# Layer 1 projections and first expert layer as three float32r products, weight rests by adding DMAs, one output product on GpSimd

## The chip, the cores and the metric

One Trainium2 chip, all 8 cores, one program on each. Each core computes one block of 128 positions for both sequences. The metric is the device time of the slowest core, in microseconds (us). TensorE is the matrix engine (PE in the profile, its weight loads PEld), VectorE is DVE, ScalarE is ACT, GpSimd is POOL, SyncE is SP.

## The reference, cut to what matters

Two layers are applied to x (2 sequences, 1024 positions, width 128). Each layer normalises x, computes an attention result s and a feed-forward result g, and returns x + s * silu(g).

Layer 0 is softmax attention with rotary embedding and a feed-forward net whose operands are quantised to a 4-bit grid. Layer 1 is this:

```python
qkvb = (h @ w_qkvb.T).reshape(slen, bsz, N_HEAD, 3 * D_HEAD + 1)   # h: normalised x, 128 wide; 16 heads of 64
q, k, v, beta = jnp.split(qkvb, [D_HEAD, 2 * D_HEAD, 3 * D_HEAD], axis=-1)
beta = sigmoid(beta); q = elu(q) + 1; k = elu(k) + 1        # then each divided by its sum over the head
...                                                        # delta-rule memory over the length of the "sequence"
attn = layer_norm(h + layer_out @ w_o.T, ln_g, ln_b)

router_probs = softmax(h @ Wr + br)                        # 4 experts, the best 2 of them kept
h1 = gelu(einsum('bsd,edf->bsef', h, W1) + b1)             # 128 -> 512 in each of 4 experts
expert_out = einsum('bsef,efd->bsed', h1, W2) + b2
out = sum over the chosen experts of expert_out * their share
```

In layer 1 the recurrence runs over the first axis of x, which has length 2. So it unrolls by hand into products of the features of "sequence" 0 and "sequence" 1 (t = 0 and 1 below), and the result of each head is a value vector times a coefficient: output 0 is v(0) times coefficient 0, output 1 is v(0) times coefficient 2 plus v(1) times coefficient 1.

## The kernel before, in words

Nothing is tiled over cores beyond the block of 128 positions. Every engine has its own program, written out by hand, and the order of instructions in it is the order of the file. Nothing plans or reorders. Engines meet at semaphores, each with a count.

**Loads.** SP issues most loads at the start, in this order: x, the gate and up weights, half of the rotary table, the down weights, WB (the layer 1 projection weights, 3092 columns: 1024 for q, 1024 for k, 1024 for v, 20 for beta and router), W1 (first expert layer, 2048 columns), ROWS, B1, B2, W2 (second expert layer), WO (output weights). GpSimd issues no DMA. Its program is short: constants, `rstd` of layer 0 (L266), two rotary sums (L273, L275), `rstd1[t]`, the inverse deviation of each sequence before layer 1 (L280, a power, which waits for the variance `ve1`), four feature products of 1024 columns (L285), and `rstd2` at the end (L294).

**Layer 0** takes the first 43 us. On ScalarE there are: the transposed query copy (L352), the size of the down weights (L324), the copies of the transposed gate and up weights (L356), `gate(0)` (L364), and the exponentials of the scores (L368).

**Layer 1.** When VectorE has `x1n[t]` (L715, needs `rstd1[t]`), TensorE transposes it (L1027), ScalarE copies it to `x1T[t]` (L395), and the projections run, each a float32 product of 128x128 with 512 columns (L1039). TensorE's order is: q(0) first half, `down(1)` (the last product of layer 0 for sequence 1, L1021), q(0) second half, k(0), v(0) first half, transpose of x1n(1), v(0) second half, q(1), k(1), the 20 small columns (L1077), v(1). The normalised row of sequence 1 hangs on `down(1)`: ScalarE's tanh of it (L390), then VectorE's chain L698 to L711, GpSimd's L280, VectorE's L715. For each of the four q and k results ScalarE runs `relu` (L423) and `exp` (L427), VectorE forms the feature (L744) and sums it (L748), and GpSimd multiplies pairs of features (L285), which VectorE reduces (L752).

**Experts.** `moe` runs over 16 slices f of 128 hidden columns. In a slice it issues `mlp1(f)`, a product with 256 columns (L1088), ScalarE applies gelu (L454), and from slice 5 on a quarter of an earlier expert's second layer (`mlp2`, four products of 128 columns, L1098) follows each `mlp1`. The accumulators for experts are in PSUM (`R1`). VectorE meanwhile works out the coefficients `cc`, then `weigh`s the values by them (L755): output 0 into `OV[:, 0]`, the first part of output 1 into `OX`, its second into `OV[:, 1]`, and adds (L843). Router shares `gw` are ready at L833. After the experts TensorE transposes the head outputs (L1116), ScalarE copies them (L447), and TensorE multiplies by WO (L1123); VectorE adds up the experts (L849), and the last layer norm follows (L863 to L881).

A float32 matmul shows up as two MATMUL records and two LDWEIGHTS records in the trace; a transpose as one of each.

Of the kernel before, what the change touches and what calls it, by code (L numbers as in the profile page):

```python
# [7 lines left out]
P = 128  # L8
# [21 lines left out]
def recurrent_d2_kernel(nc, x, w_attn0, w_gate_up, w_down, rope, w_qkvb, w_o, rows, w1, b1, w2, b2, out):  # L30
    fp32 = mybir.dt.float32
    ALU = mybir.AluOpType
    ACT = mybir.ActivationFunctionType
# [8 lines left out]
    with ctx:  # L42
# [26 lines left out]
        WDT = sb("WDT", [P, 3, D])  # L69
        WB = sb("WB", [P, NB])  # L70
        W1 = sb("W1", [P, EXPERTS * FF1])
        WO = sb("WO", [P, HD // P, D])
# [44 lines left out]
        x1n = sb("x1n", [P, SEQS, D])  # L117
        x1T = sb("x1T", [P, SEQS, P])

# [21 lines left out]
        cc = sb("cc", [P, 10, HEADS])  # L141
        OX = sb("OX", [P, HD])
        OV = WB[:, 0:2 * HD].rearrange("p (t c) -> p t c", t=SEQS)
        OT = XNT
# [24 lines left out]
        DOWN = (YY[:, 0:D], HH[:, 512:512 + D])  # L169
        X1T_SLOTS = (R0[:, 0:P], HH[:, 2 * P:3 * P])  # L170
        SM = R0[:, 768:768 + SEQS * SMALL].rearrange("p (t c) -> p t c", t=SEQS)
# [30 lines left out]
        x1_ready, var1_ready, rstd1_ready, x1n_ready = sem("x1_ready"), sem("var1_ready"), sem("rstd1_ready"), sem("x1n_ready")  # L202
        x1T_done, x1T_ready = sem("x1T_done"), sem("x1T_ready")
# [46 lines left out]
        def _(pool):  # L250
# [51 lines left out]
        def _(act):  # L302
# [164 lines left out]
        def _(dve):  # L467
# [249 lines left out]


            k0 = ffn_gated(0)
            need(k0)  # L720
# [91 lines left out]
            need(k9)  # L812
            k0 = mark(v.tensor_tensor(cc[:, 0, :], cc[:, 9, :], nd[:, 0, :], ALU.mult))
            need(k3)
            k5 = mark(v.tensor_tensor(cc[:, 5, :], cc[:, 4, :], cc[:, 3, :], ALU.mult))
            need(k0)
# [93 lines left out]
        def _(pe):  # L910
# [167 lines left out]
            last.then_inc(small_done, 1)
# [58 lines left out]
            moe(NF, NF + 1)  # L1137
            pe.wait_ge(gwT_copied, 1)
# [56 lines left out]
```

## Time and profile before

| what | value |
|---|---|
| median of 2 runs | 84.85 us (84.22 to 85.48) |
| the profiled execution | 84.36 us, span of its slowest core (core 6) 82.6 us |
| spans of the 8 cores | 79.9 to 82.6 us |
| mean granted TensorE clock of the cores | 0.924 to 0.970 |
| busy, share of the span | TensorE 82%, VectorE 78%, ScalarE 51%, GpSimd 23% |

The span runs from the first to the last instruction of core 6; 1.76 us of the profiled execution lie around it. Views are all of core 6. The granted clock is 1.00 in every stretch from 20 us on.

### The profile page before, as it was taken

What the parts mean: (1) busy time and instruction counts of PE and PEld (TensorE: products, weight loads), DVE (VectorE), ACT (ScalarE), POOL (GpSimd) and SP (SyncE); (2) the same over time, 40 slices, a digit from 0 to 9 for tenths busy, and PEclk for the clock granted to TensorE, in tenths of its full rate; (3) what the DMA queues carried; (4) which work ended last, traced back from release to release, by engine and by line L of the source; (5) the groups of instructions that cost most, each with busy time, mean ns of one, the idle gap of its engine ahead of it and who ended that gap; (6) DMA issues with size and microseconds to landing.
All of it is one profiled execution on the core that took longest, in us unless ns stands there. A gap on an engine that the chain in (4) does not pass through costs nothing.

```text
span 82.6 us, 1070 instructions; the slowest of 8 cores (79.9 to 82.6 us)
## 1 busy us (share of the span) xinstructions
PE 67.5 (82%) x337; PEld 47.7 (58%) x337; DVE 64.6 (78%) x190; ACT 41.7 (51%) x90; POOL 18.8 (23%) x25
## 2 busy tenths in 40 slices
PE   2970507998999799996879999996999999999900
PEld 2960306672444444784766543443699998999800
DVE  0029994499999998999672469967999999997970
ACT  0600590379722322996813497799955546156000
POOL 4004536070000000000040020478995000000140
PEclk9999555559999999999999999999999999999999
DMA  0989999998999700000000000000000000000011
GB/s 18 208 110 210 317 282 312 320 352 223 333 345 295 259 18 0 0 4 0 0 0 0 0 0 0 0 0 0 0 8 0 0 0 0 0 4 0 0 32 32
DMA packets 3485, 7.60 MB, mean 92 GB/s; under 512 B 404, under 2 KB 920, under 8 KB 3352
## 3 DMA queue, kind: packets, MB, share of 16 engines
q1 hardware_dynamic: 2776, 6.10, 26.9%
q10 hardware_dynamic: 704, 1.44, 5.1%
q8 instruction: 2, 0.03, 0.2%
q14 instruction: 3, 0.02, 0.1%
HBM read 7.41 MB, written 0.13 MB: 91 GB/s over the span
## 4 chain that ended last, share of the span: by engine, by line
PE 48%; DVE 17%; DMA 14%; ACT 12%; issue 3%; POOL 2%; ACTq 1%; POOLq 1%; DVEq 0%
DMA WA<-in_w_attn 14%; PE R L1098 9%; PE HH L1088 6%; PE R L1039 4%; ACT XN_ROPE L427 3%; PE HH L940 3%; ACT XNT L447 3%; PE R L929 2%; ACT XN_ROPE L423 2%; DVE smax L628 2%; PE R L934 2%; PE R L963 2%; PE HH L1039 2%; PE R L964 2%; PE YY L1039 2%
## 5 line engine op out<-in xcount | busy, mean ns | idle before, releaser
L285 POOL TENSOR_TENSOR PRT<-KCS 128x1024 f32<-128x1024 f32 x4 | 9.3, 2354 | 5.0 <-DVE KCS L744 5.0
L1098 PEld LDWEIGHTS R<-W,hT 128*128 128x128 f32 x64 | 8.9, 191 | 1.0 <-ACT hT L454 0.4
L1098 PE MATMUL R<-W,hT 128*128 128x128 f32 x64 | 9.4, 278 | 0.0
L454 ACT ACTIVATE hT<-HH,B 128x256 f32<-128x256 f32 x14 | 6.2, 476 | 4.4 <-PE HH L1088 2.6
L1088 PE MATMUL HH<-x1T,W 128*128 128x256 f32 x28 | 8.2, 387 | 0.2 <-DVE KCS L744 0.2
L280 POOL TENSOR_TENSOR rstd<-ve,minus_half 128x1 f32<-128x1 f32 x2 | 1.4, 702 | 29.3 <-DVE ve L711 29.3
L315 ACT ACTIVATE XN_ROPE<-X,nmr,rstd 128x128 f32<-128x128 f32 x14 | 5.8, 483 | 4.4 <-DVE nmr L504 4.4
L486 DVE BATCH_NORM_STATS2 st<-X 128x6 f32<-128x128 f32 x16 | 3.5, 276 | 5.7 <-DMA X<-in_x 5.7
L1039 PE MATMUL R<-WB,x1T 128*128 128x512 f32 x16 | 7.6, 598 | 0.0
L929 PE MATMUL R<-ident,XN_ROPE 128*128 128x128 f32 x16 | 4.5, 401 | 3.6 <-DVE XN_ROPE L507 3.2
L929 PEld LDWEIGHTS R<-ident,XN_ROPE 128*128 128x128 f32 x16 | 3.0, 198 | 5.7 <-DVE XN_ROPE L507 3.4
L266 POOL TENSOR_TENSOR rstd<-ve,minus_half 128x4 f32<-128x4 f32 x4 | 4.3, 1065 | 8.5 <-DVE ve L499 8.5
L918 PE MATMUL YY<-ident 128*128 128x128 f32 x22 | 4.3, 379 | 1.5 <-POOL ident L256 1.5
L1088 PEld LDWEIGHTS HH<-x1T,W 128*128 128x128 f32 x28 | 4.3, 190 | 1.4 <-issue 1.0
L320 ACT ACTIVATE XNT<-R 128x512 f32<-128x512 f32 x4 | 2.4, 597 | 5.1 <-PE R L929 5.1
L918 PEld LDWEIGHTS YY<-ident 128*128 128x128 f32 x22 | 4.0, 207 | 1.5 <-POOL ident L256 1.5
L748 DVE TENSOR_REDUCE fs<-KCS 128x16 f32<-128x1024 f32 x4 | 4.8, 1214 | 0.1
L294 POOL TENSOR_TENSOR rstd<-ve,minus_half 128x1 f32<-128x1 f32 x2 | 1.2, 587 | 15.9 <-DVE ve L874 15.9
L752 DVE TENSOR_REDUCE dots<-PRT 128x16 f32<-128x1024 f32 x4 | 4.6, 1196 | 0.0
L940 PE MATMUL HH<-XNT,WA 128*128 128x256 f32 x4 | 2.1, 674 | 2.7 <-DMA WA<-in_w_attn 2.7
L427 ACT ACTIVATE XN_ROPE<-XN_ROPE 128x1024 f32<-128x1024 f32 x4 | 4.2, 1057 | 0.1
L1039 PEld LDWEIGHTS R<-WB,x1T 128*128 128x128 f32 x16 | 2.8, 190 | 2.4 <-issue 1.9
(224 smaller groups left out, 156.9 us busy)
## 6 DMA issues: line engine op xcount, KB each, us to landing
WB<-in_w_qkvb SPq DMA_DIRECT2D x1, 1546.0 KB, 17.6
W<-in_w SPq DMA_DIRECT2D x1, 1024.0 KB, 18.9
X<-in_x SPq DMA_DIRECT2D x2, 256.0 KB, 6.2
X<-in_x ACTq DMA_DIRECT2D x2, 256.0 KB, 6.4
XN_ROPE<-in_rope SPq DMA_DIRECT2D x1, 512.0 KB, 13.4
XN_ROPE<-in_rope ACTq DMA_DIRECT2D x1, 512.0 KB, 14.2
WO<-in_w_o SPq DMA_DIRECT2D x1, 512.0 KB, 17.9
WGU<-in_w_gate_up SPq DMA_DIRECT2D x1, 384.0 KB, 10.5
```

The source lines that it names most:

```text
L285: gp.tensor_tensor(PD[:, n, :], F[:, f0, :], F[:, f1, :], ALU.mult).then_inc(prod_ready, 1)
L315: sc.activation(XN[:, i, t, :], X[:, i, t, :], ACT.Identity, bias=nmr[:, col:col + 1], scale=rstd[:, col:col + 1]).then_inc(xn_act, 1)
L427: sc.activation(EX[:, n, :], EX[:, n, :], ACT.Exp, scale=-1.0).then_inc(qk_exp, 1)
L454: sc.activation(hT[:, f % 8, :], H[f], ACT.Gelu, bias=B1[:, f:f + 1]).then_inc(hT_ready, 1)
L748: return mark(v.tensor_reduce(fs[:, n, :], by_head(F[:, n, :]), axis=X_AX, op=ALU.add))
L752: return mark(v.tensor_reduce(dots[:, n, :], by_head(PD[:, n, :]), axis=X_AX, op=ALU.add))
L918: tr(YY[:, 512:512 + P], ident[:, :], ident[:, :])
L929: last = tr(XT_SLOTS[n][:, (2 * t + i) * P:(2 * t + i + 1) * P], XN[:, 2 * n + i, t, :], ident[:, :])
L940: last = mm(HH[:, m * 256:m * 256 + 256], WA[:, m, :], XNT[:, :, 0, :], start=True, stop=True)
L1039: return mm(R[:, m * 512:m * 512 + 512], x1T[:, t, :], WB[:, col + m * 512:col + m * 512 + 512], start=True, stop=True)
L1088: mm(H[f], W1[:, f * P:(f + 1) * P], x1T[:, :, :].rearrange("p t k -> p (t k)"), start=True, stop=True).then_inc(mlp1_done, 1)
L1098: last = mm(y, hT[:, f % 8, t * P:(t + 1) * P], W2[:, f, :], start=f == ex * FT, stop=f == (ex + 1) * FT - 1)
```

## The change

The two weight matrices are loaded as before, but into WB_RAW and W1_RAW. For each weight there are now a high part, rounded to float32r and with its sign turned, and a low part, the rest.

- The high parts are made by ScalarE in four instructions: three of 1024, 1024 and 1044 columns of WB, after `copy xqT` and ahead of `size_w_down`, and one of 2048 columns of W1, after `gate(0)`.
- The rests are made by DMAs that GpSimd issues: four adding DMAs (`add_high`, RAW + HIGH into RAW), then four DMAs that write the sum as float32r (`low_part`). Each waits for its predecessor. They stand in GpSimd's program after the rotary sums and ahead of `rstd1`.
- `x1T` has three parts: minus high and high by ScalarE (two copies for one), and the rest by VectorE (`low_x1T`, one instruction for each sequence).
- Every projection and every `mlp1` is three float32r products into the same accumulator, in place of one float32 product. `down(1)` comes after all of q(0). The wait for the loads becomes a wait for the rests.
- Output 0 is multiplied by GpSimd in two halves of 512 columns, from a copy `V0` that ScalarE makes in two halves after gelu 6 and 7. VectorE's first `weigh` is gone. `OX` and `V0` lie in W1_RAW.
- Two more slices of `moe` are issued ahead of the transposes of the router shares.

```diff
+            def add_high(n, RAW, HIGH, c0, c1):
+                pool.wait_ge(high_ready, n + 1)
+                gp.dma_start(out=RAW[:, c0:c1], in_=HIGH[:, c0:c1].bitcast(fp32), accum_op=ALU.add).then_inc(low_summed[n], 16)
+
+            def low_part(n, W, RAW, c0, c1):
+                pool.wait_ge(low_summed[n], 16)
+                gp.dma_start(out=W[:, c0:c1], in_=RAW[:, c0:c1]).then_inc(low_ready[n], 16)
+
+            add_high(0, WB_RAW, WB_HIGH, 0, HD)
+            add_high(1, WB_RAW, WB_HIGH, HD, 2 * HD)
+            low_part(0, WB, WB_RAW, 0, HD)
+            add_high(2, WB_RAW, WB_HIGH, 2 * HD, NB)
+            low_part(1, WB, WB_RAW, HD, 2 * HD)
+            add_high(3, W1_RAW, W1_HIGH, 0, EXPERTS * FF1)
+            low_part(2, WB, WB_RAW, 2 * HD, NB)
+            low_part(3, W1, W1_RAW, 0, EXPERTS * FF1)
 ...
             for t in range(SEQS):
                 pool.wait_ge(var1_ready, t + 1)
                 gp.tensor_tensor(rstd1[:, t:t + 1], ve1[:, t:t + 1], minus_half[:, 0:1], ALU.pow).then_inc(rstd1_ready, 1)
 ...
+            pool.wait_ge(v0_copied, 2)
+            pool.wait_ge(gates_ready, 1)
+            for half in range(2):
+                gp.tensor_tensor(by_head(OV[:, 0, half * 512:half * 512 + 512]), by_head(V0[:, half * 512:half * 512 + 512]),
+                                 cc[:, 0, half * 8:half * 8 + 8].unsqueeze(2).broadcast_to([P, HEADS // 2, DH]), ALU.mult).then_inc(o0_ready, 1)
 ...
+            def high_part(RAW, HIGH, c0, c1):
+                return sc.activation(HIGH[:, c0:c1], RAW[:, c0:c1], ACT.Copy, scale=-1.0)
+
+            act.wait_ge(wb_in, 16)
+            high_part(WB_RAW, WB_HIGH, 0, HD).then_inc(high_ready, 1)
+            high_part(WB_RAW, WB_HIGH, HD, 2 * HD).then_inc(high_ready, 1)
+            high_part(WB_RAW, WB_HIGH, 2 * HD, NB).then_inc(high_ready, 1)
             size_w_down()
 ...
-                sc.activation(x1T[:, t, :], X1T_SLOTS[t], ACT.Copy).then_inc(x1T_ready, 1)
+                sc.activation(x1T[:, 0, t, :], X1T_SLOTS[t], ACT.Copy, scale=-1.0).then_inc(x1T_high, 1)
+                sc.activation(x1T[:, 1, t, :], X1T_SLOTS[t], ACT.Copy).then_inc(x1T_high, 1)
 
             gate(0)
+            act.wait_ge(w1_in, 16)
+            high_part(W1_RAW, W1_HIGH, 0, EXPERTS * FF1).then_inc(high_ready, 1)
 ...
                 sc.activation(hT[:, f % 8, :], H[f], ACT.Gelu, bias=B1[:, f:f + 1]).then_inc(hT_ready, 1)
+                if f in (6, 7):
+                    act.wait_ge(low_ready[3], 16)
+                    act.wait_ge(v_done, 1)
+                    sc.activation(V0[:, f % 2 * 512:f % 2 * 512 + 512], V_SLOTS[0][:, f % 2 * 512:f % 2 * 512 + 512], ACT.Copy).then_inc(v0_copied, 1)
 ...
+            def low_x1T(t):
+                dve.wait_ge(x1T_high, 2 * t + 2)
+                v.scalar_tensor_tensor(x1T[:, 2, t, :], X1T_SLOTS[t], -1.0, x1T[:, 1, t, :].bitcast(fp32), ALU.mult, ALU.add).then_inc(x1T_low, 1)
 ...
             times(q_h, 1, sg[:, 1, :], sg[:, 1, :], b[1]).then_inc(hq_ready, 1)
+            low_x1T(0)
 ...
             features(0)
+            low_x1T(1)
             s0 = sum_features(0)
 ...
-            dve.wait_ge(v_done, 1)
-            weigh(OV[:, 0, :], V_SLOTS[0][:, :], 0).then_inc(o0_ready, 1)
 ...
-            k = mark(weigh(OX[:, :], V_SLOTS[0][:, :], 2))
+            dve.wait_ge(v0_copied, 2)
+            k = mark(weigh(OX, V_SLOTS[0][:, :], 2))
 ...
+            def project(t, col, R, m, part):
+                W = WB if part == 1 else WB_HIGH
+                return mm(R[:, m * 512:m * 512 + 512], x1T[:, part, t, :], W[:, col + m * 512:col + m * 512 + 512],
+                          start=part == 0, stop=part == 2)
+
+            def project_both(t, col, R):
+                for part in range(3):
+                    if part == 2:
+                        pe.wait_ge(x1T_low, t + 1)
+                    for m in range(2):
+                        last = project(t, col, R, m, part)
+                return last
 ...
-            project(0, 0, QK_SLOTS[0], 0)
+            pe.wait_ge(low_ready[0], 16)
+            pe.wait_ge(x1T_high, 2)
+            project_both(0, 0, QK_SLOTS[0]).then_inc(qk_done, 1)
             down(1)
 ...
-                mm(H[f], W1[:, f * P:(f + 1) * P], x1T[:, :, :].rearrange("p t k -> p (t k)"),
-                   start=True, stop=True).then_inc(mlp1_done, 1)
+                for part in range(3):
+                    W = W1 if part == 1 else W1_HIGH
+                    last = mm(H[f], W[:, f * P:(f + 1) * P], x1T[:, part, :, :].rearrange("p t k -> p (t k)"),
+                              start=part == 0, stop=part == 2)
+                last.then_inc(mlp1_done, 1)
 ...
-            pe.wait_ge(w1_in, 16)
+            pe.wait_ge(low_ready[3], 16)
             moe(0, FT + 1)
```

## Rows read from the trace of the kernel before

**Rows 1.** First line of the page.

```profile
span 82.6 us, 1070 instructions; the slowest of 8 cores (79.9 to 82.6 us)
```

**Rows 2.** Chain of waits in order of time: start us, length us, what.

```profile
42.13 0.85 POOL rstd L280
...
45.32 0.71 PE HH L1021 x6
...
50.43 1.73 PE HH L1039 x4
...
52.19 1.03 ACT XN_ROPE L423
...
68.05 0.44 PE R L1098 x4
68.49 0.43 PE HH L1088 x2
...
72.74 0.45 PE HH L1116 x4
...
73.21 2.07 ACT XNT L447 x4
```

**Rows 3.** Costliest groups of the page, weight loads of the second expert layer.

```profile
L1098 PEld LDWEIGHTS R<-W,hT 128*128 128x128 f32 x64 | 8.9, 191 | 1.0 <-ACT hT L454 0.4
```

**Rows 4.** Timeline of ScalarE: start us, length, line, what, idle before it.

```profile
23.35 0.38 ACT L352 ACTIVATE xqT<-YY 128x256 f32<-128x256 f32 x1 [0.54 <-PE YY L955]
26.28 0.50 ACT L324 ACTIVATE q_d_size<-WD 128x352 f32<-128x352 f32 x1 [2.54 <-DVE WD L522]
...
29.45 0.46 ACT L364 ACTIVATE tg<-YY 128x352 f32<-128x352 f32 x1 [1.54 <-PE YY L975]
32.49 0.69 ACT L368 ACTIVATE PRT<-R,nmax 128x512 f32<-128x512 f32 x1 [2.57 <-DVE nmax L632]
...
50.00 1.06 ACT L427 ACTIVATE XN_ROPE<-XN_ROPE 128x1024 f32<-128x1024 f32 x1
```

**Rows 5.** Timeline of SP's queue, issue of the two weight loads.

```profile
3.97 1.89 SPq L236 DMA_DIRECT2D WB<-in_w_qkvb  x1
5.91 0.63 SPq L237 DMA_DIRECT2D W<-in_w  x1
```

**Rows 6.** DMA view: what, queue, KB each, median us from issue to landing.

```profile
WB<-in_w_qkvb SPq DMA_DIRECT2D x1, 1546.0 KB, 17.6
W<-in_w SPq DMA_DIRECT2D x1, 1024.0 KB, 18.9
...
out_dram<-QP SPq DMA_DIRECT2D x2, 64.0 KB, 1.5
```

**Rows 7.** Stretches: busy by engine, then clock, DMA share, GB/s moved.

```profile
24.00:26.00 2.00, 2.00 (x6) 0.95 (x5) 2.00 (x4) 0.00 (x0) 0.00 (x0) 1.00 1.08 316
26.00:28.00 2.00, 1.40 (x9) 0.73 (x7) 2.00 (x5) 1.31 (x3) 0.00 (x0) 1.00 0.98 307
28.00:30.00 2.00, 2.00 (x6) 1.13 (x7) 2.00 (x5) 0.46 (x1) 0.00 (x0) 1.00 0.24 93
```

**Rows 8.** Timeline of VectorE, start of layer 1.

```profile
48.78 0.34 DVE L715 TENSOR_SCALAR x1n<-x,mv,rstd 128x128 f32<-128x128 f32 x1 [0.68 <-POOL rstd L280]
49.06 1.23 DVE L744 SCALAR_TENSOR_TENSOR KCS<-R,XN_ROPE 128x1024 f32<-128x1024 f32 x1
```

**Rows 9.** Timeline of VectorE, coefficients and value products.

```profile
67.05 1.22 DVE L755 TENSOR_TENSOR WB<-YY,cc 128x1024 f32<-128x1024 f32 x1
68.19 0.16 DVE L820 SCALAR_TENSOR_TENSOR wsel<-rank,lexp 128x8 f32<-128x8 f32 x1
...
71.43 1.29 DVE L843 TENSOR_TENSOR WB<-WB,OX 128x512 f32<-128x512 f32 x2
72.64 2.54 DVE L849 SCALAR_TENSOR_TENSOR mo<-R,gw,mo 128x128 f32<-128x128 f32 x8
```

**Rows 10.** Timeline of GpSimd, feature products.

```profile
56.11 6.99 POOL L285 TENSOR_TENSOR PRT<-KCS 128x1024 f32<-128x1024 f32 x3 [1.00 <-DVE KCS L744]
```

More of the change, by code:

```diff
@@ L31, in recurrent_d2_kernel @@
     fp32 = mybir.dt.float32
+    f32r = mybir.dt.float32r
     ALU = mybir.AluOpType
@@ L69, in recurrent_d2_kernel @@
         WDT = sb("WDT", [P, 3, D])
-        WB = sb("WB", [P, NB])
-        W1 = sb("W1", [P, EXPERTS * FF1])
+        WB_RAW = sb("WB_RAW", [P, NB])
+        WB = sb("WB", [P, NB], f32r)
+        WB_HIGH = sb("WB_HIGH", [P, NB], f32r)
+        W1_RAW = sb("W1_RAW", [P, EXPERTS * FF1])
+        W1 = sb("W1", [P, EXPERTS * FF1], f32r)
+        W1_HIGH = sb("W1_HIGH", [P, EXPERTS * FF1], f32r)
         WO = sb("WO", [P, HD // P, D])
@@ L117, in recurrent_d2_kernel @@
         x1n = sb("x1n", [P, SEQS, D])
-        x1T = sb("x1T", [P, SEQS, P])
+        x1T = sb("x1T", [P, 3, SEQS, P], f32r)
         tb = sb("tb", [P, SEQS, HEADS])
@@ L141, in recurrent_d2_kernel @@
         cc = sb("cc", [P, 10, HEADS])
-        OX = sb("OX", [P, HD])
-        OV = WB[:, 0:2 * HD].rearrange("p (t c) -> p t c", t=SEQS)
+        OX, V0 = W1_RAW[:, 0:HD], W1_RAW[:, HD:2 * HD]
+        OV = WB_RAW[:, 0:2 * HD].rearrange("p (t c) -> p t c", t=SEQS)
         OT = XNT
@@ L169, in recurrent_d2_kernel @@
         DOWN = (YY[:, 0:D], HH[:, 512:512 + D])
-        X1T_SLOTS = (R0[:, 0:P], HH[:, 2 * P:3 * P])
+        X1T_SLOTS = (R0[:, 0:P], HH[:, 6 * P:7 * P])
         SM = R0[:, 768:768 + SEQS * SMALL].rearrange("p (t c) -> p t c", t=SEQS)
@@ L180, in recurrent_d2_kernel @@
         rope_in = [sem(f"rope_in{h}") for h in range(2)]
+        high_ready = sem("high_ready")
+        low_summed, low_ready = ([sem(f"{name}{n}") for n in range(4)] for name in ("low_summed", "low_ready"))
         wb_in, w1_in, b1_in, w2_in = sem("wb_in"), sem("w1_in"), sem("b1_in"), sem("w2_in")
@@ L208, in recurrent_d2_kernel @@
         v_done = sem("v_done")
+        v0_copied = sem("v0_copied")
         o0_ready, v1_read, o1_ready = sem("o0_ready"), sem("v1_read"), sem("o1_ready")
@@ L812, in _ @@
             need(k9)
-            k0 = mark(v.tensor_tensor(cc[:, 0, :], cc[:, 9, :], nd[:, 0, :], ALU.mult))
+            v.tensor_tensor(cc[:, 0, :], cc[:, 9, :], nd[:, 0, :], ALU.mult)
             need(k3)
             k5 = mark(v.tensor_tensor(cc[:, 5, :], cc[:, 4, :], cc[:, 3, :], ALU.mult))
-            need(k0)
-            dve.wait_ge(v_done, 1)
-            weigh(OV[:, 0, :], V_SLOTS[0][:, :], 0).then_inc(o0_ready, 1)
             dve.wait_ge(lexp_ready, 2)
@@ L831, in _ @@
             k2 = mark(v.tensor_tensor(cc[:, 2, :], cc[:, 7, :], cc[:, 8, :], ALU.mult))
+            need(k2)
             need(k)
@@ L1035, in transpose_w_down, with project_half @@
                 last.then_inc(wdT_done, 1)
-            def project(t, col, R, m):
-                return mm(R[:, m * 512:m * 512 + 512], x1T[:, t, :], WB[:, col + m * 512:col + m * 512 + 512], start=True, stop=True)
+            def project(t, col, R, m, part):
[9 more added lines that the diff above has]
+                return last
+            def project_half(t, col, R, m):
+                for part in range(3):
+                    if part == 2:
+                        pe.wait_ge(x1T_low, t + 1)
+                    last = project(t, col, R, m, part)
+                return last
             transpose_p(0, 0)
@@ L1054, in _ @@
             transpose_hidden(1)
-            pe.wait_ge(wb_in, 16)
-            pe.wait_ge(x1T_ready, 1)
-            project(0, 0, QK_SLOTS[0], 0)
+            pe.wait_ge(low_ready[0], 16)
+            pe.wait_ge(x1T_high, 2)
+            project_both(0, 0, QK_SLOTS[0]).then_inc(qk_done, 1)
             down(1)
-            project(0, 0, QK_SLOTS[0], 1).then_inc(qk_done, 1)
-            project(0, HD, QK_SLOTS[1], 0)
-            project(0, HD, QK_SLOTS[1], 1).then_inc(qk_done, 1)
+            pe.wait_ge(low_ready[1], 16)
+            project_both(0, HD, QK_SLOTS[1]).then_inc(qk_done, 1)
             def values(t, half):
-                return project(t, 2 * HD, V_SLOTS[t], half)
+                return project_half(t, 2 * HD, V_SLOTS[t], half)
+            pe.wait_ge(low_ready[2], 16)
             values(0, 0)
@@ L1068, in _ @@
             values(0, 1).then_inc(v_done, 1)
-            pe.wait_ge(x1T_ready, 2)
-            project(1, 0, QK_SLOTS[2], 0)
-            project(1, 0, QK_SLOTS[2], 1).then_inc(qk_done, 1)
+            pe.wait_ge(x1T_high, 4)
+            project_half(1, 0, QK_SLOTS[2], 0)
+            project_half(1, 0, QK_SLOTS[2], 1).then_inc(qk_done, 1)
             pe.wait_ge(feat_ready, 1)
-            project(1, HD, QK_SLOTS[3], 0)
-            project(1, HD, QK_SLOTS[3], 1).then_inc(qk_done, 1)
+            project_both(1, HD, QK_SLOTS[3]).then_inc(qk_done, 1)
             pe.wait_ge(feat_ready, 2)
             for t in range(SEQS):
-                last = mm(SM[:, t, :], x1T[:, t, :], WB[:, 3 * HD:], start=True, stop=True)
+                for part in range(3):
+                    W = WB if part == 1 else WB_HIGH
+                    last = mm(SM[:, t, :], x1T[:, part, t, :], W[:, 3 * HD:], start=part == 0, stop=part == 2)
             last.then_inc(small_done, 1)
@@ L1087, in mlp1 @@
                     pe.wait_ge(hT_ready, f - 3 if f < 6 else f - 1)
-                mm(H[f], W1[:, f * P:(f + 1) * P], x1T[:, :, :].rearrange("p t k -> p (t k)"),
-                   start=True, stop=True).then_inc(mlp1_done, 1)
+                for part in range(3):
+                    W = W1 if part == 1 else W1_HIGH
+                    last = mm(H[f], W[:, f * P:(f + 1) * P], x1T[:, part, :, :].rearrange("p t k -> p (t k)"),
+                              start=part == 0, stop=part == 2)
+                last.then_inc(mlp1_done, 1)
             def mlp2(ex, quarter):
@@ L1129, in _ @@
             moe(FT + 1, NF)
+            moe(NF, NF + 2)
             pe.wait_ge(gates_ready, 1)
@@ L1136, in _ @@
             last.then_inc(gwT_done, 1)
-            moe(NF, NF + 1)
+            moe(NF + 2, NF + 4)
             pe.wait_ge(gwT_copied, 1)
@@ L1142, in _ @@
             last.then_inc(bias_done, 1)
-            moe(NF + 1, NF + FT + 1)
+            moe(NF + 4, NF + FT + 1)
             pe.wait_ge(bias_copied, 1)
```

12 lines of the change are left out of this document (4 added, 8 removed).

## The prediction

> **What bounds the kernel now.** I read the page first, then the chain of waits, then the timelines around each edit. The profiled execution took 84.36 us around a span of 82.6 [rows 1]; the sum below is made against 84.36. The median of the two runs shown is 84.85, 0.5 above it.
>
> The chain shows three stretches that the change touches [rows 2]. At 42.13 it passes through GpSimd: `rstd1` of sequence 0, on which all of layer 1 waits. From 44 to 52 it is TensorE, projection behind projection (four records in 1.73 us, so 0.86 us for one float32 product of 512 columns), and at 52.19 it hands over to ScalarE's `relu` and `exp`. From 60 to 72.74 it is TensorE again: 0.43 us for an `mlp1`, 0.44 for the four records of a quarter of `mlp2`, no gap. Then come the transposes and ScalarE's copies. VectorE runs a second chain beside the experts: it is free for the expert sums at 72.64 [rows 9], 0.1 us before TensorE's 72.74. So a gain in the expert stage must come on both engines.
>
> **A float32r product.** No row has one. A float32 product is two records; one for 256 columns takes 0.43 / 2 = 0.215 us [rows 2]. Upper bound for a float32r product: the same 0.215 (one record at that pace), three for 0.64, worse than 0.43. Lower bound: the granted clock is 1.00 [rows 7], which is 2.4 GHz, and a column can't pass in less than a cycle, so 256 / 2.4 = 0.107, three for 0.32. I take the lower one: each float32 record takes two cycles for a column (512 columns in 0.43 us), and both records together make the full precision; one reduced product has less to do than either. The weight loads, 190 ns each [rows 3], could bound it, but four records of `mlp2` with a load each pass in 0.44 [rows 2], 0.11 for load and matmul, so a load hides behind 0.107.
> The Trainium skill, FP8 and Floating Point Precision, section TensorE Precision Notes, says that true float32 makes four passes and reduced precision reads the number truncated; by that a float32r product is a quarter of 0.43 or 0.86, the value just taken.
>
> **ScalarE's high parts.** A copy of 1024 columns within SBUF is nearest to the `exp` of the same size, 1.06 us, about 1.0 from start to start [rows 4]. WB lands at 3.97 + 17.6 = 21.6 [rows 5, 6], W1 at 5.91 + 18.9 = 24.8. After the copy at 23.35 ScalarE is idle for 2.54 us until 26.28 [rows 4]; three parts of WB end at about 26.7 and push the size of the down weights by 0.4, which VectorE, busy till 28 [rows 7], does not yet need. The W1 part, 2.0 us, fits in the 2.57 us ahead of 32.49 [rows 4]. Cost 0; without that cover it would be 5 us.
>
> **The rests: eight DMAs on a queue that `rstd1` stands in.** This decides the case. `rstd1` stands behind all eight issues in GpSimd's order, and the last (`low_part(3)`) waits for the last adding DMA to land. So everything but the lows 2 and 3 must be through the DMA engines before 42.13 less an issue. The work in front of it:
> - Start: first high part done at 24.7. (The fourth, at 31.9, is there before its add's turn.)
> - Loads still under way: (26 - 24.7) x 316 + 2 x 307 + 2 x 93 GB/s = 1.21 MB [rows 7], 3.8 us at 316 GB/s, where the DMA share says that the engines are full.
> - Adds: 2570 KB = 2.63 MB [rows 6]. Lower bound: they move like loads, 316 GB/s, 8.3 us. Upper bound: every byte crosses three times (two reads, one write) one after the other, 25 us.
> - Lows 0 and 1: 1.05 MB, 3.3 us at 316.
> - Landing and last issue: the small store lands 1.5 us after its issue [rows 6], and an issue takes 0.6 to 1.9 us [rows 5], say 0.9: 1.5 (of which 0.9 is issue) leaves 0.6, and 0.9.
> Fast end: 24.7 + 3.8 + 8.3 + 3.3 + 0.6 + 0.9 = 41.6, 0.5 us ahead of 42.13: no delay. Slow end: 58.3, 16 late. I take the fast end, as the nearest row is the loads', and those come out of HBM, which eight cores read at once, while these stay in SBUF. It is a weak choice: 0.5 us is used up when the adds run below 300 GB/s.
> The Trainium skill, Collectives: The Full Stack, section The bandwidth ceiling, says that an add in a DMA takes two source reads, and measured 32.35 GB/s for the adding phase against 62.28 for the copying one. By that the adds take 1.93 times 8.3, 7.7 us more, and `rstd1` is 7.2 late. That is the first rival.
> WB's rests 0 to 2 are asked for at 44, 46 and 48, W1's at 56; in the fast case each has landed by 43 and 47.
>
> **Projections.** Of 12 products 0.86 becomes 0.645, 2.6 us off TensorE. Little of that arrives. `down(1)` (45.32 in [rows 2]) now stands behind both halves of q(0): copies of `x1T` 0.15 later, 6 x 0.215 = 1.29 instead of 0.86, so it starts 0.4 later, and so does `x1n` of sequence 1 (48.78 [rows 8]), at 49.2. TensorE has k(0) and half of v(0) done at 48.4 and waits there for it. Then the transpose, half of v(0) 0.65, q(1) 1.29, with its last part waiting for `low_x1T(1)`, which is behind the feature of 1.23 us [rows 8]: 49.5 + 1.25 + 0.35 = 51.1. q(1) ends at 52.1, where it ended before (52.16). From there ScalarE and VectorE set the pace. Gain 0, between -0.4 and +0.4.
>
> **Experts.** The gelus start where they did. From slice 6 to 15 each `mlp1` is 0.107 us shorter: 10 x 0.107 = 1.07 us. ScalarE's two copies of V0 (some 0.5 each, as 512 columns against 1.0 for 1024) fit: a slice takes TensorE 0.32 + 0.44 = 0.77 us and ScalarE only a gelu of 0.43, so 0.34 of every slice is idle, and the 1.0 us is made up within three slices, while `mlp2` works on hidden columns of four slices before. VectorE loses one `weigh`, 68.19 - 67.05 = 1.14 [rows 9]. GpSimd's product, two halves of 1.17 (6.99 / 3 = 2.33 for 1024 columns [rows 10]), starts when the shares are ready, near 67.8, and ends at 70.2; TensorE asks for it at 71.7. Both chains give: the gain is the smaller, 1.07. The tail behind it, transposes, copies (2.07) and WO products, moves with it unchanged. If the V0 cover went, GpSimd's 2.3 us would stand ahead of the transposes, less the 1.5 in hand.
>
> **Sum:** 84.36 - 1.07 + 0 + 0 = 83.3 us, 1.3% under the profiled execution and 1.8% under the median.
>
> **Rivals.**
> 1. *The rests are late.* Place: `rstd1` of sequence 0, behind `low_part(3)` on GpSimd. Price: what the adds need above 8.8 us, all of it on the path. For: the fast end has 0.5 us in hand, and reading two operands per byte is more work than a load. Against: SBUF to SBUF, GpSimd idle for 24 us there. At 250 GB/s 10.5 us, 1.7 late: 85.0. At 200 GB/s 13.2, 4.4 late: 87.7. At half the loads' pace 16.6, 7.8 late: 91.1. Slower by 2% (86.5) means 3.2 late, adds below 219 GB/s.
> 2. *The gain doesn't reach the end.* VectorE's adds [rows 9] and GpSimd's product run side by side and slow each other, or the gelus, not TensorE, set the pace of the slices. For: the two chains were only 0.1 apart before. Against: both have room in the rows. VectorE free at 72.6 and the end at 84.3, as before.
> 3. *float32r is no cheaper for a product than a record.* `mlp1` +0.21 x 16 = 3.4, projections +5.2 of TensorE, of which the 52.16 takes some 3.5: 91. A milder form: each product waits for its own load of 190 ns [rows 3], `mlp1` 0.57 instead of 0.43, 16 x 0.14 = 2.2: 86.6.
>
> **Chances.** Forecast 0.46. Rival 1 0.36 (up to 3.2 late 0.16, over it 0.20). Rival 2 0.10. Rival 3 0.08. A measurement here tells 2% from no change: 83.15 and 86.55 around the median. The forecast of 83.3 lies just inside the first bound, and the gain of up to 0.4 on the projections would carry it over, so its 0.46 is split: 0.22 faster, 0.24 no change. Faster 0.22; within 2% 0.24 + 0.16 + 0.10 = 0.50; slower 0.20 + 0.08 = 0.28. The range starts at 82.4: 0.4 gained on the projections gives 82.9, and runs of one kernel have lain up to 0.6 from their median; 0.03 is below it. It ends at 88.0, adds at 200 GB/s and a little; 0.12 is above it (slower adds, and the 91 of rival 3). The forecast's own range is 82.4 to 84.0.
>
> **What would show it.** The adds: their time from issue to landing, and the start of `rstd1` L280's line against VectorE's variance: a wait on a DMA ahead of it is rival 1. A float32r MATMUL of 256 columns at a pace of 0.107, and 0.77 us for a slice of `moe`. ScalarE's size of the down weights at 26.7. q(1) done at 52.1 and the wait for `x1n(1)` near 48.4. End of the experts on TensorE 71.7, VectorE's expert sums from 71.5. Wrong it would be above all by the pace of an adding DMA, of which the trace of before has none, and by whatever a queue of GpSimd's own adds at the start or end of the program.

## The result: slower, and the profile after

The changed kernel takes 90.32 us (median of 12 runs, 89.5 to 92.69) against 84.75 for the kernel before in the same sessions. The ratio is 1.067, with an interval of 1.062 to 1.071. The profiled execution took 90.32 us around a span of 88.5. The forecast was 83.3; the range ended at 88.0. Some executions, here those from 91 us up, fell in a slower state of the chip, and ratios are taken without them.

The first view is GpSimd's timeline in the changed kernel: start, length, line, what, idle time before it and what ended it. L289 is an adding DMA, L293 a `low_part`, L307 `rstd1`.

```profile
25.38 1.98 POOL L289 DMA_DIRECT2D WB_RAW<-WB_HIGH  x2 [6.92 <-ACT WB_HIGH L392]
32.15 0.56 POOL L293 DMA_DIRECT2D WB<-WB_RAW  x1 [4.79 <-DMA WB_RAW<-WB_HIGH]
...
35.19 0.90 POOL L289 DMA_DIRECT2D W_RAW<-W_HIGH  x1
38.81 0.56 POOL L293 DMA_DIRECT2D WB<-WB_RAW  x1 [2.72 <-DMA WB_RAW<-WB_HIGH]
46.26 0.54 POOL L293 DMA_DIRECT2D W<-W_RAW  x1 [6.89 <-DMA W_RAW<-W_HIGH]
46.81 0.58 POOL L307 TENSOR_TENSOR rstd<-ve,minus_half 128x1 f32<-128x1 f32 x1
55.37 0.56 POOL L307 TENSOR_TENSOR rstd<-ve,minus_half 128x1 f32<-128x1 f32 x1 [7.98 <-DVE ve L758]
...
84.03 0.59 POOL L327 TENSOR_TENSOR rstd<-ve,minus_half 128x1 f32<-128x1 f32 x1 [7.13 <-DVE ve L925]
```

GpSimd stood for 6.89 us before the last `low_part`, until the last adding DMA had landed. `rstd1` of sequence 0 follows at 46.81, where it was at 42.13 [rows 2]. VectorE's timeline shows the other side: the variance was there at 42.28, and `x1n` waited for `rstd1`.

```profile
42.28 0.15 DVE L758 TENSOR_SCALAR ve<-mv 128x1 f32<-128x1 f32 x1
...
47.43 0.35 DVE L762 TENSOR_SCALAR x1n<-x,mv,rstd 128x128 f32<-128x128 f32 x1 [4.49 <-POOL rstd L307]
```

What that did to TensorE stands in the stretches (the columns are those of [rows 7]: PE, PEld, DVE, ACT and POOL busy, granted clock, DMA share, GB/s). The last line is the kernel before.

```profile
40.00:43.30 3.30, 3.05 (x26) 2.62 (x23) 2.50 (x9) 1.52 (x4) 0.00 (x0) 1.00 1.06 216
43.30:47.80 4.50, 0.00 (x0) 0.00 (x0) 0.37 (x3) 0.28 (x1) 1.12 (x2) 0.88 0.51 181
47.80:53.50 5.70, 5.67 (x20) 4.99 (x21) 0.76 (x3) 1.24 (x6) 0.00 (x0) 0.50 0.37 142
53.50:56.00 2.50, 1.99 (x9) 1.29 (x7) 1.59 (x7) 2.47 (x4) 0.56 (x1) 1.00 0.00 0
...
43.30:47.80 4.50, 4.39 (x19) 2.67 (x20) 1.84 (x8) 1.98 (x5) 0.00 (x0) 1.00 0.00 0
```

TensorE did nothing for 4.5 us, and came back at a granted clock of 0.50, the level of 1.2 GHz, for the 5.7 us in which it ran q(0), `down(1)` and the start of k(0).

The three instructions of GpSimd that stand on the chain cut the kernel into stretches. They can be compared over all kernels here:

| us | before | changed |
|---|---|---|
| `rstd1`(0) after ScalarE's copy at 23.35 / 23.73 | 18.78 | 23.08 |
| `rstd1`(0) to `rstd1`(1) | 6.05 | 8.56 |
| `rstd1`(1) to `rstd2`(0) | 29.92 | 28.66 |

So it is +4.3, +2.5 and -1.3 on this core, and +0.4 from before ScalarE's copy, where the new instructions have not begun (x itself landed 2.3 us later in this execution, 8.02 against 5.71): 5.9, the difference of the spans. Over the 8 cores of the changed kernel the first distance is 22.1 to 24.5 (18.8 to 19.4 before), the second 7.5 to 8.6 (6.05 before), the third 28.7 on each. A gain of about the size that was forecast is there. It stands beside a loss five times as large.

### The profile page after: what moved, and what is told of

It is laid out like the page before. It is cut to its first block, busy times and chain, and to the rows that moved or that the text cites. A ratio compares the mean times of both kernels' runs of the same rounds, so it can differ in the third digit from the quotient of the medians.

```text
span 88.5 us, 1152 instructions; the slowest of 8 cores (85.3 to 88.5 us)
## 1 busy us (share of the span) xinstructions
PE 68.3 (77%) x367; PEld 53.1 (60%) x367; DVE 64.1 (72%) x191; ACT 47.4 (53%) x98; POOL 26.6 (30%) x35
## 4 chain that ended last, share of the span: by engine, by line
PE 34%; DMA 29%; ACT 16%; DVE 9%; POOL 4%; issue 3%; POOLq 1%; DVEq 0%
DMA W_RAW<-W_HIGH 12%; DMA WB_RAW<-WB_HIGH 9%; PE R L1171 9%; DMA X<-in_x 8%; PE HH L1160 4%; PE R L980 4%; PE R L1092 3%; ACT XN_ROPE L470 2%; ACT XNT L490 2%; PE HH L991 2%; ACT XN_ROPE L466 2%; PE R L985 2%; PE HH L985 2%; DVE st L533 2%; ACT hT L497 2%
## 5 line engine op out<-in xcount | busy, mean ns | idle before, releaser
L1171 PEld LDWEIGHTS R<-W,hT 128*128 128x128 f32 x64 | 8.2, 191 | 0.4 <-ACT hT L497 0.3
L1160 PE MATMUL HH<-x1T,W_HIGH 128*128 128x256 f32 x28 | 8.1, 321 | 0.5 <-DVE KCS L796 0.5
L274 POOL TENSOR_TENSOR rstd<-ve,minus_half 128x4 f32<-128x4 f32 x4 | 4.3, 1068 | 10.8 <-DVE ve L546 10.8
L1092 PE MATMUL R<-WB_HIGH,x1T 128*128 128x512 f32 x16 | 6.7, 495 | 0.0
L1160 PEld LDWEIGHTS HH<-x1T,W_HIGH 128*128 128x128 f32 x28 | 5.2, 189 | 1.0 <-issue 0.9
L289 POOL DMA_DIRECT2D WB_RAW<-WB_HIGH x3 | 2.9, 996 | 6.9 <-ACT WB_HIGH L392 6.9
L762 DVE TENSOR_SCALAR x1n<-x,mv,rstd 128x128 f32<-128x128 f32 x2 | 0.7, 346 | 5.2 <-POOL rstd L307 5.2
L293 POOL DMA_DIRECT2D WB<-WB_RAW x3 | 1.7, 559 | 8.6 <-DMA WB_RAW<-WB_HIGH 8.6
L1092 PEld LDWEIGHTS R<-WB_HIGH,x1T 128*128 128x128 f32 x16 | 3.6, 242 | 0.8 <-DVE nlg L818 0.2
## 6 DMA issues: line engine op xcount, KB each, us to landing
W_RAW<-W_HIGH POOLq DMA_DIRECT2D x1, 1024.0 KB, 10.8
```

The source lines that it names most:

```text
L1092: return mm(R[:, m * 512:m * 512 + 512], x1T[:, part, t, :], W[:, col + m * 512:col + m * 512 + 512], start=part == 0, stop=part == 2)
L1160: last = mm(H[f], W[:, f * P:(f + 1) * P], x1T[:, part, :, :].rearrange("p t k -> p (t k)"), start=part == 0, stop=part == 2)
L1171: last = mm(y, hT[:, f % 8, t * P:(t + 1) * P], W2[:, f, :], start=f == ex * FT, stop=f == (ex + 1) * FT - 1)
```

## The experiments

**1. `rstd1` ahead of the last rest.** Theory Q says that GpSimd's queue and what follows from it are the loss.

```diff
-            low_part(3, W1, W1_RAW, 0, EXPERTS * FF1)
             for t in range(SEQS):
                 pool.wait_ge(var1_ready, t + 1)
                 gp.tensor_tensor(rstd1[:, t:t + 1], ...
+            low_part(3, W1, W1_RAW, 0, EXPERTS * FF1)
```

> Changed kernel with both rstd1 instructions of GpSimd ahead of low_part(3). Theory Q (the loss is rstd1 waiting in GpSimd's queue behind the last adding DMA, and what TensorE loses by standing idle for it): rstd1 of sequence 0 runs 0.1 us after its variance, near 42.5, TensorE keeps the granted clock of 1.00, the time falls from 90.3 to 84 (83.5 to 84.6). Rival O (order: down(1) behind six float32r products, and the float32r work itself): rstd1 moves but the time stays at 88 or more. W1's rest lands near 53, before it is asked for at 56; if not, the experts start late by the difference.

Measured: 84.14 us, ratio to the kernel before 0.993 (0.990 to 0.996). GpSimd's timeline of its slowest core:

```profile
36.92 0.56 POOL L293 DMA_DIRECT2D WB<-WB_RAW  x1 [2.70 <-DMA WB_RAW<-WB_HIGH]
41.91 0.85 POOL L306 TENSOR_TENSOR rstd<-ve,minus_half 128x1 f32<-128x1 f32 x1 [4.43 <-DVE ve L758]
48.62 0.56 POOL L306 TENSOR_TENSOR rstd<-ve,minus_half 128x1 f32<-128x1 f32 x1 [5.86 <-DVE ve L758]
49.13 0.58 POOL L293 DMA_DIRECT2D W<-W_RAW  x1
...
77.28 0.60 POOL L327 TENSOR_TENSOR rstd<-ve,minus_half 128x1 f32<-128x1 f32 x1 [7.13 <-DVE ve L925]
```

`rstd1` waits for VectorE again and for no DMA, and TensorE's granted clock stays at 1.00 in every stretch from 24 to 54 us. One line moved takes back 6.2 us: rival O falls. All eight DMAs still run, so their traffic beside the other engines is not what cost the time. The distance from `rstd1`(0) to `rstd1`(1) is 6.71, still 0.66 above the kernel before; the last distance is 28.66. W1's rest, issued at 49.13, lands 4.3 us later, ahead of the first `mlp1` at 56.12.

**2. The queue alone.** The reverse: the kernel before, with the high parts and the eight DMAs and nothing else of the change. The adds go into the high parts and the rests into buffers that nobody reads; GpSimd waits for the last of them only ahead of `rstd2`.

```diff
+            act.wait_ge(wb_in, 16)
+            high_part(WB, WB_HIGH, 0, HD).then_inc(high_ready, 1)
+            ...
+            add_high(3, W1, W1_HIGH, 0, EXPERTS * FF1)
+            low_part(2, WB_LOW, WB_HIGH, 2 * HD, NB)
+            low_part(3, W1_LOW, W1_HIGH, 0, EXPERTS * FF1)
             for t in range(SEQS):
                 pool.wait_ge(var1_ready, t + 1)
```

> Kernel before with only the high parts of ScalarE and the eight DMAs of GpSimd added, into buffers that nobody reads; all products stay float32 and output 0 stays on VectorE. Theory Q: rstd1 as late as in the changed kernel (3 to 5.6 us by core), TensorE idle and then at the lower clock, time 84.7 + 4.5 + 1 to 2 = 90 to 91.5, so the queue alone is worth more than the whole loss. Rival O: without float32r and without the moved down(1) it costs under 1 us, 85.5 or less.

Measured: 91.39 us, ratio 1.078 (1.075 to 1.081). GpSimd's timeline:

```profile
46.61 0.53 POOL L291 DMA_DIRECT2D W_LOW<-W_HIGH  x1 [5.53 <-DMA W_HIGH<-W]
47.16 0.58 POOL L304 TENSOR_TENSOR rstd<-ve,minus_half 128x1 f32<-128x1 f32 x1
54.87 0.56 POOL L304 TENSOR_TENSOR rstd<-ve,minus_half 128x1 f32<-128x1 f32 x1 [7.13 <-DVE ve L746]
...
84.90 0.55 POOL L318 TENSOR_TENSOR rstd<-ve,minus_half 128x1 f32<-128x1 f32 x1 [15.09 <-DVE ve L909]
```

The queue alone costs 6.6 us, more than the whole change does. 54.87 - 47.16 = 7.71 here without any float32r product and with `down(1)` in its old place, where 6.05 stood: 1.7 us of that stretch come from the late start itself. In it TensorE's granted clock is 0.50 from 46 to 52 us.

**3. Kept warm.** How much of the stretch is the clock? The changed kernel, with 34 transposes of the identity in the idle time.

```diff
             attend(1)
+            for _ in range(34):
+                tr(YY[:, 512:512 + P], ident[:, :], ident[:, :])
             transpose_x1n(0)
```

> Changed kernel, with 34 float32 transposes of the identity (0.11 us each, 3.7 us) on TensorE after the attention of sequence 1, where it stood idle for 4.5 us; GpSimd's queue is as in the changed kernel. Theory C (part of the loss is the clock that TensorE lost in that idle time): the granted clock stays 1.00 through the projections, rstd1 of sequence 1 comes 6.7 us after that of sequence 0 and not 7.5 to 8.6, time down from 90.3 by 1 to 1.8, to 88.5 to 89.3. Rival: the idle time itself is all of the loss, 90.3.

Measured: 88.28 us, ratio 1.044 (1.041 to 1.047). GpSimd's timeline:

```profile
46.82 0.58 POOL L307 TENSOR_TENSOR rstd<-ve,minus_half 128x1 f32<-128x1 f32 x1
53.26 0.56 POOL L307 TENSOR_TENSOR rstd<-ve,minus_half 128x1 f32<-128x1 f32 x1 [5.86 <-DVE ve L758]
```

And two stretches of it, columns as above:

```profile
43.00:47.00 4.00, 3.72 (x35) 3.48 (x32) 0.00 (x0) 0.28 (x1) 0.71 (x2) 1.00 0.62 185
47.00:53.00 6.00, 5.16 (x27) 4.07 (x27) 2.54 (x9) 2.82 (x7) 0.41 (x1) 1.00 0.45 175
```

`rstd1`(0) is as late as in the changed kernel, at 46.82, and the distance to `rstd1`(1) shrinks from 8.56 to 6.44; it is 6.43 or 6.44 on all 8 cores. Work that computes nothing made the kernel 2.0 us faster (90.32 to 88.28), a little more than the 1 to 1.8 expected, as the clock stayed at 1.00. The other 4.1 of the 6.2 us are the wait (88.28 against 84.14 in experiment 1).

**4. Plain copies in place of the adds.** Is it adding that is slow, or any eight DMAs in a chain? The four adding DMAs copy HIGH over RAW here, so that the low parts are copies of the high ones and no rests.

```diff
-                gp.dma_start(out=RAW[:, c0:c1], in_=HIGH[:, c0:c1].bitcast(fp32), accum_op=ALU.add).then_inc(low_summed[n], 16)
+                gp.dma_start(out=RAW[:, c0:c1], in_=HIGH[:, c0:c1].bitcast(fp32)).then_inc(low_summed[n], 16)
```

> Changed kernel with the four adding DMAs as plain copies of the same bytes, so that the rests are not rests. Theory A (adding is what makes them slow, two reads for each byte): the copies move at 300 GB/s or more, the last one lands near 40 to 42, rstd1 is 0 to 1 late, time 84 to 85.5. Rival B (bytes and fixed costs of eight chained DMAs, adding or not): the last copy lands within 1 us of where the adding one did (46), time 89.5 to 90.5.

Measured: 84.24 us, ratio 0.994 (0.990 to 0.997). GpSimd's timeline:

```profile
24.00 0.76 POOL L289 DMA_DIRECT2D WB_RAW<-WB_HIGH  x1 [5.79 <-ACT WB_HIGH L392]
...
41.36 0.53 POOL L293 DMA_DIRECT2D W<-W_RAW  x1 [5.24 <-DMA W_RAW<-W_HIGH]
42.09 0.85 POOL L307 TENSOR_TENSOR rstd<-ve,minus_half 128x1 f32<-128x1 f32 x1 [0.20 <-DVE ve L758]
```

From the first issue to the issue behind the last copy it is 17.4 us (24.00 to 41.36), 20.9 with adds (25.38 to 46.26). The DMA views of both kernels have W1's part from issue to landing (the first fence is the changed kernel, the second this one):

```profile
WB_RAW<-WB_HIGH POOLq DMA_DIRECT2D x2, 512.0 KB, 7.3
...
W_RAW<-W_HIGH POOLq DMA_DIRECT2D x1, 1024.0 KB, 10.8
```

```profile
WB_RAW<-WB_HIGH POOLq DMA_DIRECT2D x2, 512.0 KB, 7.2
...
W_RAW<-W_HIGH POOLq DMA_DIRECT2D x1, 1024.0 KB, 7.6
```

The first two of WB, issued while loads from HBM still run, take the same time added or copied (7.3 and 7.2). Behind the loads, an added megabyte lands 3.2 us later than a copied one. On the eight cores the first issue and the last are 19.9 to 22.3 us apart with adds and 15.8 to 17.5 with copies, medians 21.6 and 17.2. Theory A holds in that adding is what is slow; that the second read is the reason is argued, and no run shows it. There is little room: with copies `rstd1` waits for its variance on four cores, this one among them by 0.20 us, and on the other four it still comes 0.2 to 0.7 us late.

**5. The rests on GpSimd itself.** No DMAs; one `tensor_tensor` for each rest.

```diff
-            add_high(0, WB_RAW, WB_HIGH, 0, HD)
 ...
-            low_part(3, W1, W1_RAW, 0, EXPERTS * FF1)
+            def low_rest(n, W, RAW, HIGH, c0, c1):
+                pool.wait_ge(high_ready, n + 1)
+                gp.tensor_tensor(W[:, c0:c1], RAW[:, c0:c1], HIGH[:, c0:c1].bitcast(fp32), ALU.add).then_inc(low_ready[n], 16)
```

> Changed kernel without any of the eight DMAs: GpSimd computes each rest with one tensor_tensor (RAW + HIGH into float32r). At 2.33 us for 1024 columns as the feature products take, 5140 columns are 11.7 us, from 25 to about 37 to 40, all before rstd1 is asked for. Theory Q: rstd1 near 42.5, time 84 (83.5 to 84.8). Rival O: 88 or more. Rival P (GpSimd and VectorE disturb each other in SBUF): VectorE's instructions with two SBUF operands between 25 and 38 get longer than 0.52 us for 352 columns, and layer 0 ends late by up to 3 us, time 85 to 87.

Measured: 93.77 us, ratio 1.107 (1.104 to 1.110). The expectation named the mechanism as rival P and sized it far too small. GpSimd's timeline, then VectorE's:

```profile
24.10 8.31 POOL L289 TENSOR_TENSOR WB<-WB_RAW,WB_HIGH 128x1024 fp32r<-128x1024 f32 x3 [6.10 <-ACT WB_HIGH L383]
36.61 4.52 POOL L289 TENSOR_TENSOR W<-W_RAW,W_HIGH 128x2048 fp32r<-128x2048 f32 x1 [4.19 <-ACT W_HIGH L383]
51.65 0.84 POOL L298 TENSOR_TENSOR rstd<-ve,minus_half 128x1 f32<-128x1 f32 x1 [10.52 <-DVE ve L749]
```

```profile
24.66 2.91 DVE L560 TENSOR_TENSOR WGU<-WGU,q_w_scale 128x768 f32<-128x768 f32 x1
27.50 2.67 DVE L560 TENSOR_TENSOR WD<-WD,q_d_inv 128x352 f32<-128x352 f32 x1
...
37.94 3.23 DVE L689 TENSOR_SCALAR q_h_twice<-q_h_amax 128x22 f32<-128x22 f32 x1
```

A product of 768 columns took 2.91 us instead of the 0.90 of experiment 1, one of 352 columns 2.67 instead of 0.51, and an instruction on 22 columns, 0.18 us elsewhere, stood for 3.23 until GpSimd's instruction of 2048 columns ended at 41.13. With one more, 0.91 instead of 0.52, these four are 7.6 us longer, while the products beside them that read PSUM kept their time (`KCS<-R,XN_ROPE`, 1.87 for three against 1.88). `rstd1`(0) came at 51.65, against 41.91 on the same core of experiment 1: 9.7 late. The other 2 us are not taken apart here. The Trainium skill, SBUF — State Buffer, section Who interferes with whom, says that VectorE and GpSimd share a pair of ports under an exclusive lock, held for the whole instruction; the trace agrees, 3.23 us for 22 columns.

**6. `down(1)` back between the halves of q(0)**, on top of experiment 1.

```diff
-            project_both(0, 0, QK_SLOTS[0]).then_inc(qk_done, 1)
+            project_half(0, 0, QK_SLOTS[0], 0)
             down(1)
+            project_half(0, 0, QK_SLOTS[0], 1).then_inc(qk_done, 1)
```

> As the run with rstd1 ahead of the last rest (84.14 us), and down(1) back between the first and the second half of q(0). There rstd1 of sequence 1 came 6.71 us after that of sequence 0, against 6.05 in the kernel before. Theory O1 (those 0.66 us are down(1) behind six products, three of them 0.65 us): the distance falls to about 6.1 to 6.3 and the time by 0.3 to 0.6, to 83.6 to 83.8. Rival: the 0.66 are the second copy of x1T and VectorE's low part, the distance stays at 6.5 or more and the time at 84.1.

Measured: 83.82 us, ratio 0.990 (0.987 to 0.993). GpSimd's timeline:

```profile
42.22 0.85 POOL L306 TENSOR_TENSOR rstd<-ve,minus_half 128x1 f32<-128x1 f32 x1 [1.23 <-DVE ve L758]
48.28 0.56 POOL L306 TENSOR_TENSOR rstd<-ve,minus_half 128x1 f32<-128x1 f32 x1 [5.21 <-DVE ve L758]
...
77.06 0.60 POOL L327 TENSOR_TENSOR rstd<-ve,minus_half 128x1 f32<-128x1 f32 x1 [7.12 <-DVE ve L925]
```

The distance is 6.06, as in the kernel before: the 0.66 were the order and nothing else. In time it shows as 0.3 us, with intervals that overlap (0.990 to 0.996 without it). This version is 1.0% faster than the kernel before and the fastest of all here.

**7. Output 0 back on VectorE**, on top of experiment 1, and **8. output 0 on GpSimd alone**, on top of the kernel before.

```diff
+            need(k0)
+            dve.wait_ge(v_done, 1)
+            weigh(OV[:, 0, :], V_SLOTS[0][:, :], 0).then_inc(o0_ready, 2)
 ...
-            for half in range(2):
-                gp.tensor_tensor(by_head(OV[:, 0, half * 512:half * 512 + 512]), ...
 ...
-                if f in (6, 7):
-                    ...
-                    sc.activation(V0[:, f % 2 * 512:f % 2 * 512 + 512], ...
```

The diff is that of 7; VectorE's wait for `V0` becomes one for the last rest. In 8 the same lines are changed the other way round in the kernel before, with a buffer of its own for V0.

> As the run with rstd1 ahead (84.14 us), with output 0 back on VectorE (1.14 us) and ScalarE's two copies of V0 gone. Theory V (VectorE's chain would bound the experts' end again): free for the expert sums 1.1 later than TensorE is done with the experts, time up by 0.6 to 1.1, 84.8 to 85.2. Rival: the copies of V0 and the two-sided SBUF traffic cost as much as the weigh, no change, 84.0 to 84.3.

> Kernel before with one part of the change alone: output 0 on GpSimd in two halves from a copy by ScalarE, nothing in float32r, no DMAs. Theory V: TensorE's experts end at 72.7 as before, so VectorE's 1.1 us saved gain 0 to 0.3: 84.5 to 84.8. Rival: VectorE alone sets the end, gain 1.1: 83.6.

Measured: 7 takes 85.11 us, ratio 1.006 (1.003 to 1.009), against 0.993 with the product on GpSimd. 8 takes 84.88, ratio 1.003 (1.000 to 1.005). The first row of each pair is VectorE's start on the expert sums, the second TensorE's on the transposes; first 7, then 8:

```profile
73.60 2.54 DVE L894 SCALAR_TENSOR_TENSOR mo<-R,gw,mo 128x128 f32<-128x128 f32 x8
...
72.63 1.09 PE L1180 MATMUL HH<-ident,WB_RAW 128*128 128x128 f32 x8
```

```profile
72.18 2.54 DVE L858 SCALAR_TENSOR_TENSOR mo<-R,gw,mo 128x128 f32<-128x128 f32 x8
...
73.17 1.04 PE L1122 MATMUL HH<-ident,WB 128*128 128x128 f32 x8
```

In 7 TensorE is early and VectorE late by 1.0; in 8 it is the other way round by 1.0. Before, they met within 0.1 us. From `rstd1`(1) to `rstd2`(0) the distance is 29.92 before, 29.87 with output 0 on GpSimd alone, 29.55 with float32r alone, 28.66 with both. Each half of the change alone moves one of two equally long chains and gains 0.05 and 0.37 us; together they gain 1.26.

## Why the prediction was wrong

**The step that failed** is the term "Adds: 8.3 us at 316 GB/s" in the sum for the queue. The sum had 16.0 us from the first issue (24.7) to the landing of the last add (40.7). The copies of experiment 4 took 17.0 (24.00 to 33.44 + 7.6 = 41.04), so the sum of bytes, landings and issues was right to 1.0 us for DMAs that move like loads. The adds took 20.6 (25.38 to 35.19 + 10.8 = 45.99): 3.6 us more than the copies on this core, and 4.4 by the medians of the eight. So adding cost 11.9 to 12.7 us where 8.3 stood, 1.4 to 1.5 times as much, an estimate of 207 to 221 GB/s for the 2.63 MB. Of the way from the forecast 41.6 to 46.81, 3.6 is the adding, 1.0 is what the copies also took beyond the sum, and 0.7 is a first issue at 25.38 instead of 24.7, of which 0.4 comes from the later loads of this execution.

The text had called this choice weak, with 0.5 us in hand, and took the fast end all the same because its row was nearest. But that row was of another operation, one that doesn't add. The Trainium skill, Collectives: The Full Stack, section The bandwidth ceiling, gives 62.28 and 32.35 GB/s for the copying and the adding phase of a collective. Its ratio of 1.93 was too much here, and 1.0 too little; the runs lie about midway. Late rests had a chance of 0.36, and 0.20 of it was for more than 3.2 us.

**The first rival was right in place and wrong in price.** It gave `rstd1` 4.4 late at 200 GB/s. The variance was written at 42.28, `rstd1` starts 0.23 us after it in the kernel before (41.90 to 42.13), and it started at 46.81: 4.3 late. The rival made 87.7 of that, as if a late start only shifts what follows. TensorE, idle for 4.5 us, then ran for 5.7 us at 0.50, worth 2.0 us (experiment 3). The prediction had no term for the clock, which is to put it at nothing without a reason. With 2.0 for it, with the 84.14 of experiment 1 in place of 83.3 (0.8) and with a wait of 4.1 instead of 4.4, 87.7 becomes the 90.3 measured; so the range, which ended at 88.0 on this rival's account, missed. The page of the kernel before has such a stretch at its start: the digits 5 of its clock row, from 8.3 to 18.6 us (each digit is 2.07 us), begin in an idle time of TensorE that lasts 3.19 us and ends at 8.96.

```profile
PE   2970507998999799996879999996999999999900
...
PEclk9999555559999999999999999999999999999999
```

**Projections, "gain 0, between -0.4 and +0.4".** This term was off at both ends. Ahead of `rstd1`(1) 0.66 was lost (experiments 1 and 6), where 0.4 was counted. The prediction's own terms give 0.58 (0.15 + 1.29 - 0.86), and the six products took 1.47 us instead of 1.29, three of them ahead of `down(1)` without need. Behind `rstd1`(1) about 0.5 was gained, where q(1) was to end when it had ended before, with ScalarE and VectorE setting the pace from there: the first `mlp1` starts 8.00 us after `rstd1`(1) in the kernel before (56.18) and 7.51 after it in the changed one (62.88).

**float32r.** The lower bound was the right choice, and each product is about a tenth slower than it (TensorE's timeline, changed kernel, start to start): 0.23 us for 512 columns where 0.215 was counted, 0.12 for 256 where it was 0.107, and 0.20 from the first product after a float32 one to the next.

```profile
54.63 0.40 PE L1092 MATMUL YY<-WB_HIGH,x1T 128*128 128x512 f32 x1
54.86 0.40 PE L1092 MATMUL YY<-WB,x1T 128*128 128x512 f32 x1
...
67.75 0.36 PE L1160 MATMUL HH<-x1T,W_HIGH 128*128 128x256 f32 x1
67.95 0.28 PE L1160 MATMUL HH<-x1T,W 128*128 128x256 f32 x1
68.07 0.28 PE L1160 MATMUL HH<-x1T,W_HIGH 128*128 128x256 f32 x1
68.19 0.61 PE L1171 MATMUL R<-W,hT 128*128 128x128 f32 x4
```

Most slices of `moe` take 0.80 us (67.75 to 68.55) instead of 0.88, where 0.77 was forecast. Rival 3 falls, as a slice got shorter.

**Experts.** Right in mechanism, and close in sum partly by luck. Ten slices were to give 1.07. From the first `mlp2` to the one behind slice 15 they gave 0.60 (8.91 us in the kernel before, the first two lines; 8.31 in the changed one):

```profile
59.85 0.71 PE L1098 MATMUL R<-W,hT 128*128 128x128 f32 x4
68.76 0.61 PE L1098 MATMUL R<-W,hT 128*128 128x128 f32 x4
...
66.47 0.71 PE L1171 MATMUL R<-W,hT 128*128 128x128 f32 x4
74.78 1.50 PE L1171 MATMUL R<-W,hT 128*128 128x128 f32 x12
```

The first `mlp2` itself comes 0.57 us sooner after `rstd1`(1) (11.10 against 11.67), nearly all of it the 0.5 of the projections. Together with a little behind the slices that makes the 1.26 of the third distance. That both engines' chains had to give was right (experiments 7 and 8), and rival 2 falls in the version without the queue. GpSimd's product took 2.04 us for both halves and was done before it was asked for.

**ScalarE's high parts.** Right: 2.96 us for three parts of WB and 1.90 for W1, both in idle time. The size of the down weights came 0.2 us later against the copy before it, and `gate(0)` and the exponentials behind it not at all.

The sum of 83.3 was for a kernel in which `rstd1` waits for no DMA. That kernel, experiment 1, takes 84.14, and 83.82 with `down(1)` in place. Of the 0.8 between, 0.3 is the order, and 0.4 that the sum was made against an execution of 84.36 where the median of the kernel before is now 84.75. Against that median experiment 1 gains 0.6, the 1.26 less the 0.66.

## What to carry to other kernels

An issue of a DMA that waits for another DMA holds up everything behind it on its engine: before placing it, ask what else stands behind it, however small, and put the small instruction on the chain first. Price an operation that the trace lacks by what it does and not by the row that looks like it, and let a margin of 0.5 us on a 16 us sum count as no margin. A wait on the chain of TensorE can cost more than its length, here 2.0 us of clock behind 4.1 of wait; and where two engines finish together, measure a saving on one only together with the saving on the other.

## What the runs showed of the hardware

- Adding DMAs within SBUF, four with 2.63 MB in a chain with copies, took 3.6 us more than plain copies in their place (4.4 by the medians of the eight cores), and one of 1 MB 3.2 us more (10.8 against 7.6 from issue to landing). An adding issue takes GpSimd 0.89 to 0.99 us, a copy's 0.53 to 0.58, the first one 0.76.
- A float32r product of 512 columns takes 0.23 us and one of 256 columns 0.12 at a granted clock of 1.00. At 0.50 a pair of 512 columns takes 0.85 (50.02 to 50.87 in the timeline), so 0.43 for one, nearly twice the 0.23.
- TensorE idle for 4.5 us came back at a granted clock of 0.50; the same time filled with transposes kept it at 1.00 and saved 2.0 us.
- GpSimd's instruction on 2048 columns of two SBUF operands held a VectorE instruction on 22 columns for 3.23 us. Four VectorE instructions within SBUF got 7.6 us longer in that run; what the other 2 us of its delay come from, the runs do not separate.
